# Offset planes of a deformable convolution: only their margins zeroed, the first pair of images convolved while the second is normed, the second pair's units turned between planes

## The chip, the cores and the metric

The kernel runs on one core of one Trainium2 chip. The metric is the device time of one execution in microseconds (us). TensorE (PE) multiplies matrices and turns tiles (a matmul with the identity), its weight loads have rows of their own (PEld); VectorE is DVE, ScalarE is ACT, GpSimd is POOL, and SyncE (SP) issues transfers.

## The reference, cut to what matters

The program is a network of four layers over `x` of shape 4 x 64 x 64 x 64 (images, channels, rows, columns). The change lies in the first half of the first layer, a deformable convolution: the channels are normed, a 3x3 convolution of the normed image gives 18 offsets per pixel, every pixel's nine taps are sampled bilinearly at places that the offsets move, and a second convolution mixes the samples.

```python
x = x + _L0_conv_ref(_ln_c(x), L0_conv_w_off, L0_conv_w_conv)
...
def _deform_forward(x, w_off, w_conv):
    offset = _offset_conv(x, w_off)          # 3x3, padding 1
    ...
    py = base_y.astype(x.dtype)[None] + dy
    px = base_x.astype(x.dtype)[None] + dx
    sampled = _bilinear_gather(x, py, px)
    return jnp.einsum('bckhw,ock->bohw', sampled, w_conv.reshape(O, C, K * K))
```

Behind it come a mixture of experts, a wavelet-like convolution, three expert-choice layers, a masked convolution and an attention. None of these is touched.

## The kernel before, in words

Tokens lie on partitions. `X` and `deform_normed` hold 128 tiles of 128 tokens by 64 channels. The four images are two pairs (`s`), and each pair is cut into 8 bands of 8 rows: a band of a pair is a unit, `u` from 0 to 15, units 0 to 7 being the first pair. A unit has four tiles by pixel parity, `q` = 0 to 3.

`deform_offsets` is one block, in which each engine runs its own list, in order, and waits for the others by semaphores:

- The norm (`layer_norm`) works in eight groups of two units, in two halves of four groups. DVE sums, ACT makes the mean, POOL subtracts it (`d_centred`), ACT squares, DVE sums again, ACT takes the root (`d_std`, once for each half), DVE inverts it and scales (`deform_normed`). A half is a pair of images.
- TensorE turns each unit (four transposes, `d_turned`, two buffers of PSUM in turn), and ACT copies it into `d_planes` with two instructions: for each pair, four parity planes of 32 x 32 pixels with a margin of one on each side, 34 x 34, with channels on partitions. The margins have to be zero.
- The convolution takes a plane of a pair at a time, eight in all (`n` = 0 to 7; 0 to 3 are the first pair): 18 matmul instructions, one for each tap and half of the plane, into one of two buffers `d_conv`. ACT copies the result out (`d_off_ch`), TensorE turns it back (`turn_back`, four transposes into `d_back`) behind the next plane, and ACT copies it into `off`, two instructions for each plane.
- When the first four planes are in `off`, DVE works out the sampling places and weights of the first pair (`Sampling.vector_steps`).
- SP issues zeros for the borders of a table in device memory, and then, when the first half is normed, 128 transfers that write the first pair into that table.

The block ends when all engines have reached its end. The next block, `deform_and_mix`, starts with the lists for all engines; there POOL issues 1152 gathers from the table (`g_corners`), one for each tile and tap, as soon as DVE has copied the first indices.

In the kernel before, POOL zeroes all of `d_planes` with one instruction behind its eight subtractions, ACT's first copy into the planes waits for it, and TensorE turns all 16 units before the first plane is convolved: it waits for all 32 copies.

Of the kernel before, what the change touches and what calls it, by code (L numbers as in the profile page):

```python
# [10 lines left out]
ACT = mybir.ActivationFunctionType  # L11
AX_X = mybir.AxisListType.X
ds = bass.ds
# [3 lines left out]
P = 128  # L17
PAIRS = B // 2
BANDS = 8
BAND = 8 * W  # L20
Q = 4
UNITS = PAIRS * BANDS
# [321 lines left out]
HH = H // 2  # L344
# [3 lines left out]
def planes_evac(act, planes, turned, turned_ready, planes_ready, s):  # L348

    with act.Fori(0, BANDS // 2) as gg:  # L350
        for r in range(2):
            act.wait_ge(turned_ready, gg * 2 + (s * BANDS + r + 1))
            for h in range(2):
                rows = planes[:, s, 2 * h:2 * h + 2, ds(gg * 8 + (r * 4 + 1), 4), 1:1 + HH]
                act.activation(rows, turned[:, r, 2 * h * P:2 * (h + 1) * P]
                               .rearrange("p (b i j) -> p b i j", b=2, i=4), ACT.Copy).then_inc(planes_ready, 1)


def turn_units(pe, k, ln, turned, turned_ready, evac_done, evacs=1):

    for u in range(UNITS):
        ln.wait_unit(pe, u)
        if u >= 2:
            pe.wait_ge(evac_done, evacs * (u - 1))
        for q in range(Q):
            mm = pe.transpose(turned[:, u % 2, q * P:(q + 1) * P], unit_tiles(ln.normed, u, q), k.ident[:])
        mm.then_inc(turned_ready, 1)  # L370
# [86 lines left out]
def deform_offsets(nc, k, w_off_dram, normed_buf, table, table_out, sampling, pos_y_dram, pos_x_dram, cell_dram):  # L457

    with ExitStack() as sems, ExitStack() as ctx:
# [21 lines left out]

        @block.sync
# [28 lines left out]
        @block.gpsimd  # L511
        def _(pool):
            ln.gpsimd_centre(pool)
            pool.memset(planes[:], 0.0).then_inc(planes_zero, 1)

        @block.scalar
        def _(act):
# [10 lines left out]
            def evacuate(s):  # L528
                act.wait_ge(planes_zero, 1)
                planes_evac(act, planes, turned, turned_ready, planes_ready, s)  # L530

            ln.scalar_squares(act, evacuate)
            for n in range(PLANES):
# [3 lines left out]
                if n:  # L537
                    offsets(n - 1)
            offsets(PLANES - 1)

        @block.tensor
        def _(pe):
            turn_units(pe, k, ln, turned, turned_ready, planes_ready, 2)
            pe.wait_ge(w_in, 16)
            pe.wait_ge(planes_ready, 2 * UNITS)
# [10 lines left out]
            for n in range(PLANES):  # L556
                s, q = n // Q, n % Q
                if n >= 2:

                    pe.wait_ge(off_ch_ready, n - 1)  # L560
                for t in range(K3):

# [8 lines left out]
                if n:  # L571
                    turn_back(n - 1)
            turn_back(PLANES - 1)
# [1859 lines left out]
```

## Time and profile before

| what | us |
|---|---|
| median of 3 runs (lowest, highest) | 3547.49 (3546.19, 3550.55) |
| profiled execution, its own time | 3547.87 |
| its span, first to last instruction | 3546.0 |
| around the span | 1.87 |
| block of the offsets, in the span | about 23 to 134 |
| block of the gathers, in the span | about 134 to 1617 |

The page of the profile gives busy times of 2969.1 us for PE (84% of the span), 2257.6 for DVE, 1209.4 for ACT and 1377.3 for POOL. They are averages over a dozen stages; what the change can move lies in the first 134 us.

### The profile page before, as it was taken

The page shows a single profiled execution, that of the slowest core. Times are in us where ns is not written, and L with a number is a line of the kernel's source. Part 1 is how long each engine was busy: PE and PEld are TensorE (multiplying, and loading weights), DVE is VectorE, ACT ScalarE, POOL GpSimd, SP SyncE. Part 2 cuts the span into 40 slices and gives each one's busy share as a digit, 9 for nine tenths or more (in the row PEclk, how much of TensorE's full clock was granted, in tenths as well). Part 3 has the DMA queues.
Part 4 walks back from the last instruction along what each step waited for, and adds up shares of the span by engine and source line. Part 5 has one row for each costly group of instructions (what it writes and reads, how often), then busy time and mean ns, then how long its engine had stood idle before and what let it go on. Part 6 is the DMA issues. An engine that isn't in the chain of part 4 may idle for free. (4 is left out here: it accounts for less than half of the span.)

```text
span 3546.0 us, 44002 instructions
## 1 busy us (share of the span) xinstructions
PE 2969.1 (84%) x16555; PEld 1932.0 (54%) x16555; DVE 2257.6 (64%) x3442; ACT 1209.4 (34%) x1770; POOL 1377.3 (39%) x1303
## 2 busy tenths in 40 slices
PE   5688888888888888886985585799999999999997
PEld 3377776767777777773654363244444444444445
DVE  4656666656666656566957776566666666666644
ACT  4011111111111111114534353555455455554444
POOL 2377777777777777765962201000000000000000
PEclk8888788888787888887997797699999999999998
DMA  4653333333333333330003011000000000000004
GB/s 126 136 148 104 105 105 105 104 105 104 104 105 104 105 104 105 105 90 10 0 0 64 0 32 28 1 1 1 1 1 1 1 1 1 1 1 1 1 1 104
DMA packets 147448, 196.07 MB, mean 55 GB/s; under 512 B 93540, under 2 KB 106822, under 8 KB 146823
## 3 DMA queue, kind: packets, MB, share of 16 engines
q0 software_dynamic: 55296, 151.07, 14.5%
q1 hardware_dynamic: 92039, 43.43, 5.2%
q8 instruction: 79, 1.29, 0.2%
q14 instruction: 34, 0.28, 0.0%
HBM read 172.90 MB, written 21.50 MB: 55 GB/s over the span
## 5 line engine op out<-in xcount | busy, mean ns | idle before, releaser
L657 POOL DMA_INDIRECT g_corners<-corner_table,g_index x1152 | 1096.0, 951 | 439.0 <-issue 350.6
L823 PE MATMUL g_turned<-ident,g_weighted 128*128 128x128 f32 (+1 forms) x5120 | 804.5, 329 | 156.0 <-DVE g_weighted L674 156.0
L823 PEld LDWEIGHTS g_turned<-ident,g_weighted 128*128 128x128 f32 (+1 forms) x5120 | 771.5, 232 | 224.3 <-DVE g_weighted L674 184.8
L2235 DVE TENSOR_REDUCE a_piece_max<-a_pieces 128x1 f32<-128x1024 f32 x492 | 602.0, 1224 | 360.6 <-PE a_pieces L2054 358.1
L2203 ACT ACTIVATE a_probs<-a_scores 128x1024 f32<-128x1024 f32 x512 | 503.5, 1021 | 582.3 <-PE a_scores L2130 581.7
L674 DVE TENSOR_TENSOR g_weighted<-g_corners,g_weight_now 128x2304 f32<-128x2304 f32 x128 | 327.0, 2554 | 301.3 <-DMA g_corners<-corner_table,g_index 288.6
L2086 PE MATMUL a_outs<-a_probs,a_value 128*64 128x512 f32 x2048 | 496.9, 606 | 0.0
L874 ACT ACTIVATE g_sample_t<-g_turned 128x512 f32<-128x512 f32 x128 | 76.4, 597 | 945.6 <-PE g_turned L823 945.6
L2040 POOL COPY a_value<-layer_normed 128x1008 f32<-128x1008 f32 x8 | 8.2, 1027 | 975.0 <-PE a_outs L2086 956.0
L2127 PE MATMUL a_scores<-a_query_hh,a_key 128*128 128x512 f32 x1024 | 317.9, 430 | 3.8 <-DVE a_query_hh L2246 1.9
L831 PE MATMUL g_product<-g_w_conv,g_sample_t 128*128 128x64 f32 (+1 forms) x1280 | 187.8, 284 | 107.6 <-ACT g_sample_t L876 107.6
L2086 PEld LDWEIGHTS a_outs<-a_probs,a_value 128*64 128x64 f32 x2048 | 124.5, 136 | 236.6 <-issue 229.1
L831 PEld LDWEIGHTS g_product<-g_w_conv,g_sample_t 128*128 128x128 f32 (+1 forms) x1280 | 161.6, 190 | 147.1 <-ACT g_sample_t L876 138.5
L2054 PE MATMUL a_pieces<-a_key,a_query_hh 64*128 64x512 f32 x984 | 222.8, 449 | 1.3 <-DVE a_piece_max L2235 1.3
L2127 PEld LDWEIGHTS a_scores<-a_query_hh,a_key 128*128 128x128 f32 x1024 | 174.6, 189 | 89.2 <-issue 48.3
L2054 PEld LDWEIGHTS a_pieces<-a_key,a_query_hh 64*128 64x128 f32 x984 | 92.3, 184 | 222.3 <-DVE a_piece_max L2235 211.7
L979 POOL TENSOR_TENSOR w_feats<-w_feats,w_scaled 128x1024 f32<-128x1024 f32 x80 | 188.7, 2361 | 26.7 <-ACT w_scaled L1011 21.1
L2130 PE MATMUL a_scores<-a_query_ll,a_key 64*128 64x512 f32 x1024 | 188.9, 447 | 0.0
L852 PE MATMUL m_expert_out<-m_experts,m_tok_t 65*128 65x512 f32 x256 | 152.5, 726 | 1.7 <-DVE m_scaled L745 1.7
L1272 POOL MEMSET e_inv_own<- 128x2 f32 x3 | 0.3, 99 | 359.1 <-POOLq L57 359.1
L2130 PEld LDWEIGHTS a_scores<-a_query_ll,a_key 64*128 64x128 f32 x1024 | 76.6, 185 | 94.2 <-issue 94.2
L748 DVE TENSOR_REDUCE m_mixed<-m_scaled 128x128 f32<-128x1024 f32 x64 | 122.8, 1918 | 2.2
(362 smaller groups left out, 3334.0 us busy)
## 6 DMA issues: line engine op xcount, KB each, us to landing
g_corners<-corner_table,g_index POOLq DMA_INDIRECT x1152, 2.7
corner_table<-deform_normed SPq DMA_DIRECT2D x256, 64.0 KB, 1.8
e_w<-in_L_ffn_weight_dram SPq DMA_DIRECT2D x3, 2080.0 KB
load_x<-in_x_dram SPq DMA_DIRECT2D x4, 1024.0 KB, 7.4
out_dram<-layer_normed SPq DMA_DIRECT2D x16, 256.0 KB, 2.1
e_sel<-in_sel_dram SPq DMA_DIRECT2D x3, 512.0 KB
w_proj<-in_proj_dram SPq DMA_DIRECT2D x1, 768.0 KB, 4.5
c_blocks<-in_conv_w_dram SPq DMA_DIRECT2D x1, 576.0 KB
```

The lines of the kernel that those rows point to most:

```text
L657: pool.indirect_dma_start(corners[r][:, t].rearrange("p k c -> p (k c)"), None, rows[s], bass.IndirectOffsetOnAxis(ap=index_now[r][:, t:t ...
L674: dve.tensor_tensor(weighted[s % 2][:].rearrange("p n (k c) -> p k n c", c=C), corners[s][:], wt, ALU.mult) .then_inc(weighted_ready, 1)
L823: mm = pe.matmul(turned[0:part, h * P:(h + 1) * P], weighted[s % 2][:, n, at], k.ident[:], start=(n == 0), stop=(n == 3))
L831: mm = pe.matmul(product[:, 0:C], sample_t[0:part, h, :], w_conv[0:part, h, :], start=(h == 0), stop=(h == 4))
L852: mm = pe.matmul(expert_out[:, t, :], tok_t[:, (2 * a + t) * P:(2 * a + t + 1) * P], experts[:], start=True, stop=True)
L979: pool.tensor_tensor(acc, acc, scaled[:, tap % 2, :], ALU.add).then_inc(pool_done, 1)
L2054: mm = pe.matmul(out[:, e, :], query_hh[own_half(e), at:at + P], keys, start=True, stop=True)
L2086: mm = pe.matmul(outs[e * C:(e + 1) * C, :], value[:, 2 * u + e, :], probs[:, g % 4, e, :], start=(u == 0), stop=(u == STEPS - 1), skip_gr ...
L2127: pe.matmul(scores[:, r, e, :], key[n % 2][:, tiles[r][e]], query_hh[:, at], start=True, stop=False)
L2130: mm = pe.matmul(scores[:, r, e, :], key[n % 2][own_half(e), tiles[r][e]], query_ll[own_half(e), at], start=False, stop=True)
L2203: act.activation(probs[:, u % 4], scores[:, u % 2], ACT.Exp).then_inc(probs_ready, 1)
L2235: dve.tensor_reduce(piece_max[:, a, h:h + 1], banks.rearrange("p e q -> p (e q)"), AX_X, ALU.max, negate=True).then_inc(done, 1)
```

## The change

Three edits in `deform_offsets`, and the loop of ACT's copies is written out.

1. POOL no longer zeroes all planes. Ahead of its subtractions it zeroes the margins alone, with four instructions: for each pair the top and bottom rows, and for each pair the left and right columns. TensorE waits for them, ahead of its first plane; ACT's copies do not.
2. TensorE turns units 0 to 7, waits for their 16 copies and convolves. ACT copies units 0 to 7 before it takes the second root (as it did), and then goes on to the planes' results.
3. Units 8 to 11 are turned behind plane 1 and units 12 to 15 behind plane 2, and ACT copies them there. Plane 4 waits for all 32 copies. Plane 3 is turned back inside plane 4, behind its second tap, and ACT copies it into `off` ahead of plane 4's result.

```diff
-def planes_evac(act, planes, turned, turned_ready, planes_ready, s):
-
-    with act.Fori(0, BANDS // 2) as gg:
-        for r in range(2):
-            act.wait_ge(turned_ready, gg * 2 + (s * BANDS + r + 1))
-            for h in range(2):
-                rows = planes[:, s, 2 * h:2 * h + 2, ds(gg * 8 + (r * 4 + 1), 4), 1:1 + HH]
-                act.activation(rows, turned[:, r, 2 * h * P:2 * (h + 1) * P]
-                               .rearrange("p (b i j) -> p b i j", b=2, i=4), ACT.Copy).then_inc(planes_ready, 1)
-
-
-def turn_units(pe, k, ln, turned, turned_ready, evac_done, evacs=1):
-
-
-
-
-    for u in range(UNITS):
+def turn_units(pe, k, ln, turned, turned_ready, evac_done, evacs=1, units=range(UNITS)):
+    for u in units:
         ln.wait_unit(pe, u)
         if u >= 2:
             pe.wait_ge(evac_done, evacs * (u - 1))
...
+        def units_behind(n):
+
+            return range(BANDS + 4 * (n - 1), BANDS + 4 * n) if n in (1, 2) else ()
...
         def _(pool):
+            for margin in (planes[:, :, :, 0:PADH:PADH - 1, :], planes[:, :, :, 1:1 + HH, 0:PADH:PADH - 1]):
+                for s in range(PAIRS):
+                    pool.memset(margin[:, s], 0.0).then_inc(planes_zero, 1)
             ln.gpsimd_centre(pool)
-            pool.memset(planes[:], 0.0).then_inc(planes_zero, 1)
...
-            def evacuate(s):
-                act.wait_ge(planes_zero, 1)
-                planes_evac(act, planes, turned, turned_ready, planes_ready, s)
-
-            ln.scalar_squares(act, evacuate)
+            def evacuate(units):
+                for u in units:
+                    act.wait_ge(turned_ready, u + 1)
+                    g = u % BANDS
+                    for h in range(2):
+                        rows = planes[:, u // BANDS, 2 * h:2 * h + 2, 4 * g + 1:4 * g + 5, 1:1 + HH]
+                        act.activation(rows, turned[:, u % 2, 2 * h * P:2 * (h + 1) * P]
+                                       .rearrange("p (b i j) -> p b i j", b=2, i=4), ACT.Copy).then_inc(planes_ready, 1)
+
+            def first_pair(h):
+                if h == 0:
+                    evacuate(range(BANDS))
+
+            ln.scalar_squares(act, first_pair)
             for n in range(PLANES):
                 act.wait_ge(conv_ready, n + 1)
 
                 act.activation(off_ch[:, n % 2, :], conv[:, n % 2, :], ACT.Copy).then_inc(off_ch_ready, 1)
-                if n:
+                if n == Q - 1:
                     offsets(n - 1)
+                    offsets(n)
+                elif n and n != Q:
+                    offsets(n - 1)
+                evacuate(units_behind(n))
             offsets(PLANES - 1)
...
         def _(pe):
-            turn_units(pe, k, ln, turned, turned_ready, planes_ready, 2)
+            turn_units(pe, k, ln, turned, turned_ready, planes_ready, 2, range(BANDS))
             pe.wait_ge(w_in, 16)
-            pe.wait_ge(planes_ready, 2 * UNITS)
+            pe.wait_ge(planes_zero, 2 * PAIRS)
+            pe.wait_ge(planes_ready, 2 * BANDS)
...
+                if n == Q:
+                    pe.wait_ge(planes_ready, 2 * UNITS)
                 for t in range(K3):
+                    if n == Q and t == 2:
+
+                        turn_back(n - 1)
...
                 mm.then_inc(conv_ready, 1)
-                if n:
+                if n and n != Q:
                     turn_back(n - 1)
+                turn_units(pe, k, ln, turned, turned_ready, planes_ready, 2, units_behind(n))
             turn_back(PLANES - 1)
```

On POOL, from the start of the block, the kernel before has this order:

```order
L511 UNCONDITIONAL_BRANCH
L114 ISA
L114 TENSOR_TENSOR d_centred<-X,d_mean 128x1024 x8
L514 MEMSET d_planes 128x9248
L459 UNCONDITIONAL_BRANCH
```

and the changed kernel this one:

```order
L500 UNCONDITIONAL_BRANCH
L504 MEMSET d_planes 128x4x2x34 x2
L504 MEMSET d_planes 128x4x32x2 x2
L114 ISA
L114 TENSOR_TENSOR d_centred<-X,d_mean 128x1024 x8
```

The zeroing moved from behind the subtractions to ahead of them, and shrank from 9248 elements on each partition to 2 x 272 and 2 x 256.

On TensorE, from the start of the block, the kernel before has all 64 transposes of the 16 units first, then two planes (36 matmuls), and from there a turning back and a plane by turns:

```order
L541 UNCONDITIONAL_BRANCH
L369 MATMUL d_turned<-ident,deform_normed 128x128 x64
L568 MATMUL d_conv<-d_planes,d_w_off 64x512 x36
L553 MATMUL d_back<-ident,d_off_ch 128x128 x4
L568 MATMUL d_conv<-d_planes,d_w_off 64x512 x18
```

The changed kernel has there:

```order
L354 MATMUL d_turned<-ident,deform_normed 128x128 x32
L578 MATMUL d_conv<-d_planes,d_w_off 64x512 x36
L558 MATMUL d_back<-ident,d_off_ch 128x128 x4
L354 MATMUL d_turned<-ident,deform_normed 128x128 x16
L578 MATMUL d_conv<-d_planes,d_w_off 64x512 x18
L558 MATMUL d_back<-ident,d_off_ch 128x128 x4
L354 MATMUL d_turned<-ident,deform_normed 128x128 x16
L578 MATMUL d_conv<-d_planes,d_w_off 64x512 x18
L558 MATMUL d_back<-ident,d_off_ch 128x128 x4
L578 MATMUL d_conv<-d_planes,d_w_off 64x512 x4
L558 MATMUL d_back<-ident,d_off_ch 128x128 x4
L578 MATMUL d_conv<-d_planes,d_w_off 64x512 x32
```

Half of the transposes moved behind planes 1 and 2, four units at each place, and plane 3 is turned back behind four matmuls of plane 4; the last row runs on from plane 4 into plane 5. The number of matmuls is the same.

## Rows read from the trace of the kernel before

**Rows 1.** The page, costliest groups: busy, mean ns, idle before and its releasers.
```profile
L657 POOL DMA_INDIRECT g_corners<-corner_table,g_index x1152 | 1096.0, 951 | 439.0 <-issue 350.6
```

**Rows 2.** Timeline, 131 to 137 us: start, duration, engine, line, [idle before, releaser].
```profile
131.25 0.46 DVE L440 CAST index<-i_at 128x576 int32<-128x576 f32 x1
...
133.27 0.47 ACT L524 ACTIVATE off<-d_back 128x144 f32<-128x144 f32 x2 [0.30 <-PE d_back L553]
...
134.58 0.39 DVE L775 COPY g_index<-index 128x9 int32<-128x9 int32 x4 [2.87 <-PEq L57]
...
135.62 1.15 POOL L657 DMA_INDIRECT g_corners<-corner_table,g_index  x1 [88.43 <-DVE g_index L775]
```

**Rows 3.** Timeline, 39 to 66 us.
```profile
39.38 7.81 POOL L514 MEMSET d_planes<- 128x9248 f32 x1
...
41.66 1.56 PEld L369 LDWEIGHTS d_turned<-ident,deform_normed 128*128 128x128 f32 x8 [20.87 <-DVE deform_normed L178]
...
47.49 1.22 ACT L355 ACTIVATE d_planes<-d_turned 128x256 f32 x4 [6.96 <-POOL d_planes L514]
...
56.73 1.57 PEld L369 LDWEIGHTS d_turned<-ident,deform_normed 128*128 128x128 f32 x8 [3.09 <-DVE deform_normed L178]
...
58.78 1.57 PEld L369 LDWEIGHTS d_turned<-ident,deform_normed 128*128 128x128 f32 x8 [0.48 <-issue]
...
62.11 0.66 ACT L355 ACTIVATE d_planes<-d_turned 128x256 f32 x2 [0.54 <-PE d_turned L369]
62.88 0.52 PEld L369 LDWEIGHTS d_turned<-ident,deform_normed 128*128 128x128 f32 x4 [0.48 <-issue]
...
65.32 0.23 PEld L568 LDWEIGHTS d_conv<-d_planes,d_w_off 128*64 128x64 f32 x4 [1.17 <-issue]
```

**Rows 4.** Timeline, 80 to 108 us.
```profile
80.97 0.42 PEld L553 LDWEIGHTS d_back<-ident,d_off_ch 128*128 128x128 f32 x4 [0.81 <-issue]
80.97 0.66 PE L553 MATMUL d_back<-ident,d_off_ch 128*128 128x128 f32 x4
...
81.56 7.96 PE L568 MATMUL d_conv<-d_planes,d_w_off 128*64 128x512 f32 x36
...
89.44 0.42 PEld L553 LDWEIGHTS d_back<-ident,d_off_ch 128*128 128x128 f32 x4 [0.81 <-issue]
...
107.59 0.76 DVE L415 TENSOR_TENSOR i_at<-off,i_pos_y 128x576 f32<-128x576 f32 x1 [47.50 <-ACT off L524]
```

**Rows 5.** POOL's timeline in the masked convolution, 1973 to 1979 us.
```profile
1974.34 2.57 POOL L1617 MEMSET c_planes<- 128x272 f32 x8
```

**Rows 6.** POOL's groups by shape: busy, mean ns of one.
```profile
L1617 POOL MEMSET c_planes<- 128x256 f32 x4 | 1.8, 454 | 0.0
L1617 POOL MEMSET c_planes<- 128x272 f32 x4 | 1.4, 338 | 0.0
```

**Rows 7.** Timeline, 20 to 25 us, the start of the block.
```profile
22.86 0.33 SPq L484 DMA_DIRECT2D d_w_off<-in_w_off_dram  x1
...
24.53 1.90 POOL L114 TENSOR_TENSOR d_centred<-X,d_mean 128x1024 f32<-128x1024 f32 x1 [24.09 <-ACT d_mean L122]
```

**Rows 8.** Stretches: length, busy (instructions) of PE, PEld, DVE, ACT, POOL, then granted clock.
```profile
56.50:62.50 6.00, 5.54 (x24) 4.44 (x24) 3.58 (x4) 3.04 (x10) 0.00 (x0) 0.50 0.58 124
...
65.00:134.00 69.00, 67.77 (x320) 24.20 (x320) 23.01 (x33) 8.62 (x25) 0.00 (x0) 1.00 0.41 87
```

**Rows 9.** The same columns, in the block of the gathers.
```profile
185.00:187.00 2.00, 0.09 (x1) 0.00 (x0) 2.00 (x1) 0.00 (x0) 1.63 (x2) 0.75 1.01 230
187.00:192.80 5.80, 5.62 (x26) 5.62 (x27) 0.68 (x4) 0.00 (x0) 4.35 (x5) 0.50 0.95 230
```

**Rows 10.** TensorE's weight loads in the masked convolution, units turned between planes.
```profile
2046.53 0.90 PEld L1828 LDWEIGHTS c_turned<-ident,layer_normed 128*128 128x128 f32 x8
```

**Rows 11.** The same stretch of the masked convolution, columns of Rows 8.
```profile
2045.00:2050.00 5.00, 5.00 (x30) 4.13 (x29) 4.01 (x8) 3.67 (x7) 0.00 (x0) 1.00 0.01 3
```

**Rows 12.** SP's issues, 105 to 142 us.
```profile
104.74 7.05 SPq L454 DMA_DIRECT2D corner_table<-deform_normed  x14
```

## The prediction

> **What bounds the kernel now.** The page's chain of work that ended last covers only the last few per cent of the span and says nothing of the stage that is changed. So I go from the page's costliest group to the stage that feeds it. That group is POOL's 1152 gathers. Each is busy 0.951 us; the idle time before them is 439.0 us, of which 350.6 is the pause that POOL itself makes between two issues (0.30 us each) [rows 1]. What is left, 88.4 us, is one single wait: the one ahead of the first gather [rows 1, 2]. From 135.62 us on POOL therefore issues gathers without waiting for anyone once, 0.951 + 0.304 = 1.255 us each, 1446 us in all. That block is as long as its gathers: start them earlier, and all that follows comes earlier by as much.
>
> Next I read in the timeline what holds the first gather. It waits for DVE's copy of the indices, which is the first thing that DVE does in the new block, and that waits for the block before to end: DVE's own list there ended at 131.71, ACT's at 133.74, and the copy starts at 134.58 [rows 2]. So the block of the offsets ends with the chain PE and ACT (the last plane, turned back and copied), and DVE is 2.0 us behind being the bound. SP has issued its last table write at 111.79 [rows 12], 22 us ahead.
>
> Then I follow PE's chain backwards. From the first convolution (its weight load at 65.32) to the last copy at 133.74 it is 68.42 us, in which TensorE is busy 67.77 of 69.00 at full clock [rows 2, 3, 8]: no slack, eight planes one behind the other. What stands ahead of 65.32 is the turning. Units 0 and 1 were turned from 41.66 on; then ACT's first copy waited until 47.49 for POOL's memset (39.38 and 7.81 long), and after the first pair TensorE waited for the second half of the norm until 56.73 [rows 3]. The second pair's eight units took from 56.73 to 65.32, 8.59 us. Neither wait nor the second pair is something that the first pair's planes need.
>
> **The change, part by part.**
>
> *The margins on POOL.* Four memsets of 272 and 256 elements. The masked convolution has the same two shapes, 338 and 454 ns each, and eight of them in one run took 2.57 us [rows 5, 6]: four take 1.3 us in a run, 1.6 by their single times. They stand ahead of the first subtraction, which waits for ACT's mean until 24.53 anyway; the other engines enter the block at about 22.9 [rows 7]. 22.9 + 1.3 to 1.6 = 24.2 to 24.5: hidden, cost 0, at most 0.1. If that cover went, each us would delay all eight subtractions, the root and the scaling behind them. The 7.81 us behind the subtractions go away.
>
> *The first pair.* TensorE's first transposes stay at 41.66, since what releases them (DVE's scaling) does not change. Without the wait for the memset ACT is free by then (idle since 47.49 - 6.96 = 40.53), so eight units go through as the second pair did in the kernel before, from a start at the same half clock: 8.59 us [rows 3, 8]. The first plane starts at 41.66 + 8.59 = 50.25 instead of 65.32, which is **15.07 earlier**. Should the clock rise sooner than in that stretch, a few units go at the full pace and up to 0.8 us more comes off.
>
> *ACT's second root* stands behind the first pair's copies as before, so the second half of the norm comes some us earlier with them. Even where it lay before, its first unit could be turned at 56.73 [rows 3], and now it is wanted at about 66.5: hidden by planes 0 and 1.
>
> *The second pair, between planes.* Two groups of four units, behind the turning back of planes 0 and 1. The trace of before shows no such group, so I build it. At full clock four transposes are 0.66 us [rows 4]; ACT's two copies take 0.66, and a load waits 0.11 behind the copy that frees its buffer (62.77 to 62.88) [rows 3]. With two buffers: units one and two at once; the third's loads at 0.66 + 0.05 + 0.66 + 0.11 = 1.48; the fourth a copy later, 2.14; its loads 0.42; the next plane's first load 0.17 behind (80.97 + 0.42 to 81.56 [rows 4]). That is **2.7 us a group, 5.4 for both**. ACT is free for it: its copy of plane 0's offsets ends before the first unit is turned. Bounds: at half clock four units took 58.78 + 1.57 + 0.17 - 56.73 = 3.79 [rows 3], 7.6 for both; in the masked convolution the loads of eight transposes between planes take 0.90 where nothing waits for copies [rows 10], which is 3.6 for the 32 of both groups. I take 5.4, near the middle and built from rows of these very instructions.
>
> *The turning back of plane 3* costs the same inside plane 4 as between two planes: a plane with one is 89.44 - 80.97 = 8.47 us [rows 4], and the number of turnings is the same. Plane 4's wait for 32 copies is long met. What it brings is an early `off`: plane 3 is turned back at about 50.25 + 15.65 (two planes) + 0.59 + 2.7 + 8.47 + 2.7 + 8.47 + 2.3 = 91.1, and DVE starts 1.2 later at 92.3 (before, 80.97 + 3 x 8.47 = 106.38 and 107.59 [rows 4]). Its 24.1 us (107.59 to 131.71 [rows 2, 4]) end at 116.4.
>
> *The sum.* 15.07 - 5.4 = 9.7 us. PE and ACT end the block at about 133.74 - 9.7 = 124.1; DVE (116.4) and SP (111.8, unchanged) are both ahead of that, so PE stays the bound, and the gathers start at about 126 instead of 135.62. The next block moves as a whole, the second pair's table writes and DVE's second sampling included, so nothing in it meets anything new. Against the profiled execution's own time, 3547.87 - 9.7 = 3538.2; the median of the runs lies 0.4 lower. I forecast **3538.0 us**. About 0.2%, 7.1 us, is what a measurement of this kernel can tell from no change.
>
> **Rivals.**
>
> *The clock falls in the groups* (chance 0.10). In the block of the gathers TensorE's clock fell within an idle stretch of 2.1 us, and then stayed at the half for some 5.8 us of work [rows 9]. A group has pauses of about half a us while TensorE waits for ACT. If they let the clock fall each time, the group runs at the half pace (1.1 more) and the work behind it for up to 6 us (3 more): twice 4.1 is 8.2, the gain is 1.5, and the time 3546.3. Against it: from 65 to 134 it stayed full through every turning back [rows 8], and in the masked convolution units turned between planes ran at 1.00 [rows 11].
> The Trainium skill, "TensorE: Matmul & The Clock Gate", section "A second HAM failure mode: psum-queue depth-cycling", has this very pattern as a danger: groups of matmuls that cycle through PSUM banks, with small idle times between them, make the clock swing between its two levels. By that rule it would be the 3546.3; the rows named just now speak against it for pauses as short as here.
>
> *Slower: the clock falls in the first group and stays low* (0.04). Planes 2 to 7 are six times 7.7 us of streaming, which at the half level would cost 46 us more: 3538 + 46 = 3584. It decides against the change from 9.7 us of full-clock work on that is done at the half level, a plane and a quarter. The rows of 65 to 134 speak against it, since TensorE is busy nearly all the time there [rows 8].
>
> *DVE becomes the bound* (0.05). If plane 3's offsets came no earlier than before, DVE would end at 131.7 as now, the gain would be 2.0 and the time 3545.9. It begins to matter when plane 3 reaches `off` after 100.0 (124.1 - 24.1); I have 92.3.
>
> *The change does not do what it says* (0.03): the first plane still starts late because the first pair waits for something else than the memset, or POOL's gathers stop being a row without waits. The time would be anywhere from 3540 to 3548.
>
> **How the numbers follow.** The forecast holds 0.78. Its own range comes from the group's bounds, 15.07 - 7.6 = 7.5 to 15.07 - 3.6 + 0.8 = 12.3 us of gain, 3535.6 to 3540.4, with about 1.5 us for the scatter of the runs: 3534 to 3542, which is the range. Of the forecast's 0.78 some 0.74 lie beyond 7.1 us. With 0.02 of the third and fourth rivals, faster is 0.76; within 0.2% is 0.19 (the first rival, most of the third and fourth, 0.04 of the forecast); slower 0.05.
>
> **What would show it.** In the profile after: memsets on POOL of 0.34 and 0.45 us ending before its first subtraction at about 24.5; ACT's first copy at about 43 with no wait for POOL; the first plane's load at 50.3; two groups of transposes between planes, 2.7 us each with a granted clock of 1.00; DVE's sampling from about 92; the first gather at about 126, and from there 1152 gathers with 0.30 us between them. The prediction is wrong if the clock shows 0.50 behind 66 us, if the first subtraction is late, or if the first gather comes early but POOL waits later.

## The result and the profile after

| | median us (lowest to highest, runs) | profiled execution: own time, span |
|---|---|---|
| before | 3547.78 (3543.19 to 3557.32, 20) | 3547.87, 3546.0 |
| after | 3541.14 (3528.54 to 3544.19, 20) | 3528.54, 3526.7 |

The ratio is 0.9974, with a 95% interval of 0.9966 to 0.9982: faster by 9.2 us of 3547.8, between 6.4 and 12.1. The profiled execution of after happens to be the fastest of its 20. Its span is 19.3 us below that of before, and only 10.35 of these lie ahead of the first gather; the last fences of this section show where the rest is.

The page's costliest group, after (answers to [rows 1]; busy, mean ns, idle before and its releaser):

```profile
L668 POOL DMA_INDIRECT g_corners<-corner_table,g_index x1152 | 1094.5, 950 | 436.2 <-issue 350.6
```

The row of gathers is what it was: the same 350.6 us of POOL's own pauses, and one wait, now 436.2 - 350.6 = 85.6 us. So the gain has to come from the time of the first gather, as the prediction had it.

The start of the block, after (timeline: start, duration, engine, line, [idle before, releaser]; answers to [rows 7]):

```profile
23.14 1.33 POOL L504 MEMSET d_planes<- 128x272 f32 x4 [22.70 <-POOLq L57]
...
24.80 1.90 POOL L114 TENSOR_TENSOR d_centred<-X,d_mean 128x1024 f32<-128x1024 f32 x1 [0.34 <-ACT d_mean L122]
```

The four memsets take 1.33 us and end at 24.47. POOL then still waits 0.34 us for ACT's mean: they are covered, with 0.34 to spare.

From the first transposes to the first plane, after (answers to [rows 3]):

```profile
41.93 1.57 PEld L354 LDWEIGHTS d_turned<-ident,deform_normed 128*128 128x128 f32 x8 [21.10 <-DVE deform_normed L178]
...
43.09 0.66 ACT L525 ACTIVATE d_planes<-d_turned 128x256 f32<-128x256 f32 x2 [2.28 <-PE d_turned L354]
43.86 1.57 PEld L354 LDWEIGHTS d_turned<-ident,deform_normed 128*128 128x128 f32 x8 [0.36 <-issue]
...
47.72 0.52 PEld L354 LDWEIGHTS d_turned<-ident,deform_normed 128*128 128x128 f32 x4 [0.36 <-issue]
...
50.05 0.23 PEld L578 LDWEIGHTS d_conv<-d_planes,d_w_off 128*64 128x64 f32 x4 [1.05 <-issue]
```

ACT's first copy no longer waits for POOL but for TensorE. Two units go through in 1.93 us (41.93 to 43.86, and three such steps to 47.72), where the second pair of before needed 2.05 (56.73, 58.78). The first plane begins 50.05 - 41.93 = 8.12 us behind the first transposes; before it was 65.32 - 41.66 = 23.66.

The first group of units between planes, after, and the starts of the next turning back and of DVE's sampling (answers to [rows 4]):

```profile
65.69 0.42 PEld L558 LDWEIGHTS d_back<-ident,d_off_ch 128*128 128x128 f32 x4 [0.81 <-issue]
...
66.08 0.91 PEld L354 LDWEIGHTS d_turned<-ident,deform_normed 128*128 128x128 f32 x8
...
67.61 0.97 PEld L354 LDWEIGHTS d_turned<-ident,deform_normed 128*128 128x128 f32 x8 [0.61 <-issue]
67.64 1.18 PE L354 MATMUL d_turned<-ident,deform_normed 128*128 128x128 f32 x8 [0.41 <-ACT d_planes L525]
...
68.75 0.20 PEld L578 LDWEIGHTS d_conv<-d_planes,d_w_off 128*64 128x64 f32 x4 [0.17 <-issue]
...
76.63 0.42 PEld L558 LDWEIGHTS d_back<-ident,d_off_ch 128*128 128x128 f32 x4 [0.81 <-issue]
...
91.22 0.76 DVE L400 TENSOR_TENSOR i_at<-off,i_pos_y 128x576 f32<-128x576 f32 x1 [35.89 <-ACT off L515]
```

From one turning back to the next it is 76.63 - 65.69 = 10.94 us, against 8.47 without a group [rows 4]: a group costs 2.47. TensorE stands still once in it, 0.41 us, until ACT has freed the first buffer.

The stretches around both groups, after (length, then busy time of PE, PEld, DVE, ACT, POOL with instructions, and the granted clock of TensorE; answers to [rows 8]):

```profile
65.50:69.00 3.50, 3.09 (x24) 2.33 (x24) 0.00 (x0) 2.94 (x10) 0.00 (x0) 1.00 0.61 130
76.50:80.00 3.50, 3.09 (x24) 2.33 (x24) 0.00 (x0) 3.00 (x10) 0.00 (x0) 1.00 0.60 130
```

The clock is at its upper level, 1.00, in both.

The end of the block, after (answers to [rows 2] and [rows 12]):

```profile
111.77 1.48 SPq L439 DMA_DIRECT2D corner_table<-deform_normed  x3
...
114.90 0.46 DVE L425 CAST index<-i_at 128x576 int32<-128x576 f32 x1
...
122.91 0.47 ACT L515 ACTIVATE off<-d_back 128x144 f32<-128x144 f32 x2 [0.29 <-PE d_back L558]
...
124.22 0.39 DVE L786 COPY g_index<-index 128x9 int32<-128x9 int32 x4 [8.86 <-PEq L57]
...
125.27 1.15 POOL L668 DMA_INDIRECT g_corners<-corner_table,g_index  x1 [85.55 <-DVE g_index L786]
```

The first gather is issued at 125.27 instead of 135.62. DVE's list ended at 115.36, 8.0 us ahead of ACT's at 123.38; in before it was 2.0 ahead. Measured from the first transposes, so that the start of the block drops out, the first gather comes after 125.27 - 41.93 = 83.34 us, before after 135.62 - 41.66 = 93.96: **10.62 us earlier**. This number is the one that the experiments below are compared by.

What lies behind the gathers, after:

```profile
1569.46 0.95 POOL L668 DMA_INDIRECT g_corners<-corner_table,g_index  x1 [0.30 <-issue]
1607.86 2.10 POOL L981 MEMSET w_half<- 128x576 f32 x4 [37.45 <-POOLq L57]
...
3453.95 1.28 ACT L257 ACT_TABLE_LOAD   x1 [5.96 <-PEq L57]
```

and the same places of before:

```profile
1581.23 0.94 POOL L657 DMA_INDIRECT g_corners<-corner_table,g_index  x1 [0.30 <-issue]
1619.61 2.08 POOL L970 MEMSET w_half<- 128x576 f32 x4 [37.43 <-POOLq L57]
...
3467.55 1.28 ACT L257 ACT_TABLE_LOAD   x1 [5.96 <-PEq L57]
```

The last gather and the next block come 11.8 us earlier: 10.35 from the first gather, 1.4 because the gathers themselves were a little shorter (1094.5 us busy instead of 1096.0). At the root of the last expert-choice layer it is 13.6, at the end 19.3. From that root to the end, after (length, busy time of the engines with instructions, clock of TensorE, as above):

```profile
3453.95:3526.70 72.75, 54.87 (x801) 41.06 (x801) 39.45 (x54) 39.73 (x77) 1.09 (x3) 0.90 0.50 127
```

and before:

```profile
3467.55:3546.00 78.45, 60.64 (x801) 44.62 (x801) 39.65 (x54) 39.95 (x77) 1.09 (x3) 0.83 0.46 118
```

The same 801 matmul instructions were busy 5.8 us longer in before, at a mean clock of 0.83 instead of 0.90, and the stretch is 5.7 us longer. The change touches nothing there, and a second profile of after (c0_after, below) keeps the gain at the first gather and not the rest: at the same root it is 10.5 us ahead of before (3457.09 against 3467.55), and its span is 3534.5. So of the 19.3 us some 10.6 belong to the change and 5.7 go with the clock of the last layer. The 1.4 of the gathers and the 1.8 between them and that root are not explained; among the kernels below the row of gathers scatters by more than 1.4. The interval of the ratio, 6.4 to 12.1 us, holds the 10.6.

### The profile page after: what moved, and what is told of

Read it like the earlier page. It is cut to its first block and busy times, and to the rows that moved or that the text cites. A ratio compares the mean times of both kernels' runs of the same rounds, so it can differ in the third digit from the quotient of the medians.

```text
span 3526.7 us, 43940 instructions
## 1 busy us (share of the span) xinstructions
PE 2960.4 (84%) x16555; PEld 1929.7 (55%) x16555; DVE 2258.3 (64%) x3442; ACT 1209.1 (34%) x1770; POOL 1369.5 (39%) x1306
## 5 line engine op out<-in xcount | busy, mean ns | idle before, releaser
L668 POOL DMA_INDIRECT g_corners<-corner_table,g_index x1152 | 1094.5, 950 | 436.2 <-issue 350.6
```

What stands on the lines that cost most here:

```text
L668: pool.indirect_dma_start(corners[r][:, t].rearrange("p k c -> p (k c)"), None, rows[s], bass.IndirectOffsetOnAxis(ap=index_now[r][:, t:t ...
```

## The experiments

Theory: the block is a chain on TensorE and ACT that begins with the first transposes, and each part of the change moves the first gather by what it takes off or puts on that chain. Main rivals: one of the two parts, the memset or the order of planes, does all of it; the early turning back of plane 3 is needed, since DVE would be the bound; the row of gathers gives the gain back.

All kernels compute the whole reference. e3, e4 and e8 were run and profiled once, so that only their traces are read. "Behind transposes" is the time from the first transposes' weight load to the first gather (for e6 and e7: to the seventh gather, which in before comes at 102.33 us and in after at 91.71), "gain" the difference to before. For a ratio, "us" is that share of the median of before in the same batch.

| kernel | median us (range, runs) | ratio to before [95%] | us by the ratio | behind transposes | gain |
|---|---|---|---|---|---|
| after | 3541.14 (3528.54 to 3544.19, 20) | 0.9974 [0.9966, 0.9982] | 9.2 [6.4, 12.1] | 83.34 | 10.62 |
| c0_after | 3541.43 (3534.58 to 3547.68, 12) | 0.9972 [0.9959, 0.9984] | 9.9 [5.7, 14.6] | 83.34 | 10.62 |
| e1_margins_only | 3544.10 (3537.70 to 3553.93, 12) | 0.9987 [0.9973, 1.0000] | 4.6 [0, 9.6] | 87.39 | 6.57 |
| e2_full_behind | 3543.24 (3535.82 to 3553.14, 12) | 0.9976 [0.9961, 0.9990] | 8.5 [3.6, 13.8] | 87.91 | 6.05 |
| e3_full_ahead | 3546.45 (one run) | | | 83.29 | (later start, see below) |
| e4_plane3_late | 3538.45 (one run) | | | 83.01 | 10.95 |
| e5_four_buffers | 3536.64 (3527.73 to 3546.80, 11) | 0.9959 [0.9945, 0.9973] | 14.6 [9.6, 19.5] | 80.71 | 13.25 |
| e6_early_gathers | 3534.93 (3529.40 to 3545.19, 8) | 0.9960 [0.9946, 0.9974] | 14.2 [9.2, 19.2] | 85.46 | 16.87 |
| e7_both | 3528.70 (3525.57 to 3542.56, 7) | 0.9948 [0.9930, 0.9966] | 18.5 [12.1, 24.8] | 84.69 | 17.64 |
| e8_rolled_copies | 3530.31 (one run) | | | 83.46 | 10.50 |

Every gain read from a trace lies in the interval of its ratio. The timed runs alone would not separate neighbours: most of these intervals overlap.

The gains of the kernels whose row of gathers is not cut in two are there unchanged at the 41st gather (10.63 in after, 13.24 in e5). Behind it the row is not of one length: from the 41st gather to the last it took between 1391.7 us (e3) and 1395.9 (e1), as between 7 (e2) and 22 (e1) of the 1152 gathers took over 1.1 us instead of 0.95. So at the last gather these single executions show other gains: 12.04 in after and c0_after, 4.62 in e1, 8.09 in e2, 12.38 in e5, 14.22 in e6 and 17.58 in e7. Whether this scatter belongs to a kernel or to an execution is not shown, and differences of a few us between kernels, as between e5 and after, are shown for the start of the row alone.

**c0_after** is the changed kernel again, beside e1, e2 and e3.

> The changed kernel, once more. Theory 1 (the whole gain lies ahead of the first gather): the first gather starts again at 125.3 us within 0.3, 10.3 earlier than before; what its time differs by beyond that from run to run lies in stages behind the gathers, where TensorE's clock rises earlier or later, and so its total should not repeat the 19.3 us by which the first profile's span was shorter: a profiled span of 3526 to 3543, a ratio of 0.9971 (10.3 of 3548) within about 0.0010. Rival (the change also quickens later stages): the span repeats 3527 within 2 us, and the ratio comes to about 0.9946.

Its end of the block:

```profile
125.22 1.15 POOL L668 DMA_INDIRECT g_corners<-corner_table,g_index  x1 [85.55 <-DVE g_index L786]
```

The first transposes were at 41.88, so the first gather comes 83.34 us behind them, to the digit what the first profile of after has. The stage repeats; what differs between executions lies behind it.

**e1_margins_only** zeroes the margins, but turns all 16 units before the first plane, as before.

```diff
         def units_behind(n):
-            return range(BANDS + 4 * (n - 1), BANDS + 4 * n) if n in (1, 2) else ()
+            return ()
...
             def first_pair(h):
-                if h == 0:
-                    evacuate(range(BANDS))
+                evacuate(range(h * BANDS, (h + 1) * BANDS))
...
-            turn_units(pe, k, ln, turned, turned_ready, planes_ready, 2, range(BANDS))
+            turn_units(pe, k, ln, turned, turned_ready, planes_ready, 2)
             pe.wait_ge(w_in, 16)
             pe.wait_ge(planes_zero, 2 * PAIRS)
-            pe.wait_ge(planes_ready, 2 * BANDS)
+            pe.wait_ge(planes_ready, 2 * UNITS)
...
```

Plane 3 is turned back behind plane 4, as in the kernel before.

> The margins alone: four small memsets ahead of the subtractions, ACT's copies without the wait, but all 16 units turned and copied ahead of plane 0, as before. Theory 1 (two waits were removed one behind the other, and each edit takes one of them): the first pair's copies end near 49.8 instead of 54.7, the second half of the norm comes 4.9 earlier with them, plane 0 starts at about 60.4 instead of 65.3, and the first gather at about 130.7, 4.9 before the kernel before; ratio about 0.9986. Rival (the memset was no part of the chain, since the second half of the norm or the table writes hold plane 0 back anyway): plane 0 at 65 and the first gather at 135.6, ratio 1.000.

TensorE's weight loads of the second pair in e1:

```profile
51.10 0.85 PEld L354 LDWEIGHTS d_turned<-ident,deform_normed 128*128 128x128 f32 x8 [2.98 <-DVE deform_normed L178]
...
58.60 0.23 PEld L570 LDWEIGHTS d_conv<-d_planes,d_w_off 128*64 128x64 f32 x4 [1.05 <-issue]
```

and the clock over two of these microseconds (columns as above):

```profile
51.00:52.00 1.00, 0.90 (x8) 0.85 (x8) 1.00 (x2) 0.21 (x1) 0.00 (x0) 1.00 0.63 133
...
53.00:54.00 1.00, 1.00 (x6) 1.00 (x6) 1.00 (x2) 0.33 (x3) 0.00 (x0) 0.50 0.62 134
```

The margins alone gain 6.57, more than the 4.9 expected. Of it 5.48 is the second pair's start (51.10 - 41.51 = 9.59 behind the first transposes, before 56.73 - 41.66 = 15.07): ACT's second root stands behind the first pair's copies, and those no longer wait for POOL. Not all of the 5.48 is that wait: e2 and after, which differ in the memset alone, put the first pair 12.68 - 8.12 = 4.56 apart. The other 0.92 is the copies written out (the root comes 12.92 us behind the first transposes in before, 12.45 in e2) and a clock that rose sooner in e1's first pair than in after's (1.00 against 0.50 in the stretch from 46 to 47 us; the root comes 7.44 us behind the first transposes in e1, 7.88 in after). The remaining 1.09 of the gain is the second pair itself, 58.60 - 51.10 = 7.50 us instead of 8.59: the copies written out again, and a clock that fell later. In e1, where the pair began at 51.10, it was 0.83 from 52 to 53 us and 0.50 from 53; in before, where it began at 56.73, it was 0.65 from 56 to 57 us and 0.50 from 57. The pauses ahead of the two pairs are nearly the same (2.98 and 3.09 us), so why the clock fell later in e1 stays open. That the order of planes does all is refuted; the timed ratio, whose interval ends at 1.0000, would not show it alone.

**e2_full_behind** keeps the order of after, but zeroes all planes behind the subtractions, and ACT's copies wait for that.

```diff
-            for margin in (planes[:, :, :, 0:PADH:PADH - 1, :], planes[:, :, :, 1:1 + HH, 0:PADH:PADH - 1]):
-                for s in range(PAIRS):
-                    pool.memset(margin[:, s], 0.0).then_inc(planes_zero, 1)
             ln.gpsimd_centre(pool)
+            pool.memset(planes[:], 0.0).then_inc(planes_zero, 1)
...
                 if h == 0:
+                    act.wait_ge(planes_zero, 1)
                     evacuate(range(BANDS))
...
```

> The order alone: the whole of the planes zeroed behind the subtractions as before (7.8 us, ACT's first copy waits for it until 47.5), but the first pair convolved first and units 8 to 15 turned behind planes 1 and 2. Theory 1: plane 0 starts at about 55.2 (first pair's copies end at 54.7), each group costs 2.5, and the first gather starts at 55.2 + 68.4 + 5.0 + 1.9 = 130.5, 5.1 before the kernel before; with the margins' 4.9 that makes up the 10.3 of both together. Ratio about 0.9986. Rival (the edits overlap: the pipelining hides the memset, so that it alone brings nearly everything): first gather near 126, ratio 0.9972.

ACT's first copy in e2:

```profile
46.87 1.22 ACT L523 ACTIVATE d_planes<-d_turned 128x256 f32<-128x256 f32 x4 [6.69 <-POOL d_planes L503]
```

The wait for POOL is back, and the first plane comes 53.98 - 41.30 = 12.68 us behind the first transposes. The order alone gains 6.05, where 5.1 was expected. With e1, which has no order, and after, which has both, this gives each part twice: the margins are worth 6.57 alone and 10.62 - 6.05 = 4.57 on top of the order; the order 6.05 alone and 10.62 - 6.57 = 4.05 on top of the margins. Neither is nothing and neither is all. They overlap by 2.0: the 1.09 of e1's second pair, which in after no longer stands ahead of the first plane, and the 0.92 that e1's first pair gained beyond the wait. So the 4.56 between e2 and after is the cleaner price of the memset's wait, near the 4.9 expected for it; e1's 6.57 also holds the written-out copies and the clock.

**e3_full_ahead** zeroes all planes ahead of the subtractions. It takes the cover off the memsets that the prediction costed at nothing.

```diff
-            for margin in (planes[:, :, :, 0:PADH:PADH - 1, :], planes[:, :, :, 1:1 + HH, 0:PADH:PADH - 1]):
-                for s in range(PAIRS):
-                    pool.memset(margin[:, s], 0.0).then_inc(planes_zero, 1)
+            pool.memset(planes[:], 0.0).then_inc(planes_zero, 1)
             ln.gpsimd_centre(pool)
...
```

> The changed kernel, but with the whole planes zeroed ahead of the subtractions in place of the margins: the cover of the memset taken away. Theory 1 (POOL's subtractions stand on the chain that releases the first transposes, one us for one us): the memset runs from 23.1 to 31.0, the first subtraction starts at 31.0 instead of 24.8, the first transposes at about 48.1 instead of 41.9, and the first gather at about 131.5, 6.2 later than in the changed kernel. Rival (the norm is bound by DVE's sums and ACT's squares, POOL has slack): the first transposes come less than 3 us later.

POOL, DVE and TensorE in e3:

```profile
22.73 7.80 POOL L502 MEMSET d_planes<- 128x9248 f32 x1 [22.28 <-POOLq L57]
30.57 14.91 POOL L114 TENSOR_TENSOR d_centred<-X,d_mean 128x1024 f32<-128x1024 f32 x8
...
44.45 0.55 DVE L158 RECIPROCAL d_rstd<-d_std 128x64 f32<-128x64 f32 x1 [0.35 <-ACT d_std L130]
...
46.62 1.57 PEld L354 LDWEIGHTS d_turned<-ident,deform_normed 128*128 128x128 f32 x8 [25.95 <-DVE deform_normed L178]
```

the root and its inverse in after:

```profile
38.40 0.26 ACT L130 ACTIVATE d_std<-d_vare 128x64 f32<-128x64 f32 x1
...
40.08 0.54 DVE L158 RECIPROCAL d_rstd<-d_std 128x64 f32<-128x64 f32 x1
```

Counted from the first memset, the first subtraction is 7.84 - 1.66 = 6.18 us later than in after, and the first transposes 23.89 - 18.79 = 5.10, where one us for one us was expected. The missing 1.1 was slack: in after DVE inverts the root 1.4 us after it is there (38.40 + 0.26 to 40.08), because its sums come first; in e3 it waits 0.35 us for the root. So each microsecond on POOL ahead of the subtractions delays the whole chain but for about 1.1. The memsets of after cost nothing only because they end in time.

**e4_plane3_late** turns plane 3 back behind plane 4, as the kernel before does.

```diff
-                if n == Q - 1:
-                    offsets(n - 1)
-                    offsets(n)
-                elif n and n != Q:
+                if n:
                     offsets(n - 1)
...
-                    if n == Q and t == 2:
-                        turn_back(n - 1)
...
-                if n and n != Q:
+                if n:
                     turn_back(n - 1)
```

> The changed kernel with plane 3 turned back behind plane 4, as every other plane, and copied into the offsets behind plane 4's result. Theory 1 (ACT and PE end the block at 123.4, DVE has slack): DVE starts its sampling at about 98 instead of 91.2 and ends it at about 122.2 instead of 115.4, just ahead of ACT, so the first gather stays at 125.3 within 0.3: the early turning back costs nothing and brings nothing here. Rival (DVE is the bound as soon as it starts late): the first gather comes several us later, up to 7.

DVE's first and last step of the sampling, and ACT's last copy, in e4:

```profile
96.66 0.76 DVE L400 TENSOR_TENSOR i_at<-off,i_pos_y 128x576 f32<-128x576 f32 x1 [41.92 <-ACT off L515]
...
120.36 0.46 DVE L425 CAST index<-i_at 128x576 int32<-128x576 f32 x1
...
122.34 0.47 ACT L515 ACTIVATE off<-d_back 128x144 f32<-128x144 f32 x2 [0.30 <-PE d_back L555]
```

DVE begins 5.4 us later and ends at 120.82, still 2.0 ahead of ACT at 122.81, and the first gather does not suffer: the 0.33 us by which it is earlier is the first pair's (49.47 - 41.69 = 7.78 instead of 8.12, with a clock of 0.78 in the stretch from 46 to 47 us, 0.50 there in after). The early turning back of plane 3, one part of the third edit, is worth nothing here; the rival in which DVE becomes the bound would need another 2 us of delay.

**e5_four_buffers** gives `d_turned` four buffers of PSUM, so that a group of four units waits for no copy.

```diff
-        if u >= 2:
-            pe.wait_ge(evac_done, evacs * (u - 1))
+        if u >= bufs:
+            pe.wait_ge(evac_done, evacs * (u - bufs + 1))
...
-        turned = ctx.enter_context(nc.psum_tensor("d_turned", [P, 2, BANK], F32))
+        turned = ctx.enter_context(nc.psum_tensor("d_turned", [P, 4, BANK], F32))
...
```

> The changed kernel with four PSUM buffers for turned units instead of two, so that the third and fourth unit of a group need not wait for ACT's copies. Theory 1 (a group costs 2.5 us because its second half waits for a copy): 16 transposes back to back take 1.8, the next plane starts 0.8 earlier behind each of the two groups, and the first pair, whose turning is then held up by nothing either, ends up to 0.7 earlier; the first gather starts at about 123.0, 2.3 before the changed kernel. Rival (the group is limited by TensorE's own loads and by ACT's copies that the next plane waits for): the first gather moves by less than 0.5. The time would be 2.3 of 3540, less than a measurement tells: the trace decides.

TensorE's loads in e5, the first pair and the first group:

```profile
48.07 0.23 PEld L578 LDWEIGHTS d_conv<-d_planes,d_w_off 128*64 128x64 f32 x4 [1.40 <-issue]
...
63.72 0.42 PEld L558 LDWEIGHTS d_back<-ident,d_off_ch 128*128 128x128 f32 x4 [0.81 <-issue]
64.11 1.78 PEld L354 LDWEIGHTS d_turned<-ident,deform_normed 128*128 128x128 f32 x16
...
73.94 0.31 PEld L558 LDWEIGHTS d_back<-ident,d_off_ch 128*128 128x128 f32 x3 [0.81 <-issue]
```

The 16 loads run without a pause; the period is 10.22, so a group costs 1.75 instead of 2.47, and the first pair takes 48.07 - 41.16 = 6.91 instead of 8.12. Together 2 x 0.72 + 1.21 = 2.65, and the first gather is 83.34 - 80.71 = 2.63 earlier than in after (2.3 expected). The waits for ACT's copies are what a group costs beyond its loads.

**e6_early_gathers** issues the first six gathers inside the block of the offsets, as soon as DVE has the first indices, since DVE is now 8 us ahead of ACT. To make room three scratch buffers of the sampling share one place.

```diff
+            dve.tensor_copy(first.index[:], sampling.index[:, 0, :]).then_inc(first.ready, 1)
...
+            pool.wait_ge(border_out, 16 * 4 * 2 * B)
+            pool.wait_ge(table_out[0], 16 * TABLE_DMAS)
+            pool.wait_ge(first.ready, 1)
+            for t in range(EARLY):
+                first.gather(pool, t)
...
```

The next block begins with the seventh.

> The changed kernel, with POOL's first six gathers moved into the block of the offsets: DVE copies the first tile's indices as soon as its sampling has ended (115.4), and POOL issues six of the 1152 gathers there when the first pair's table is written; buffers of the sampling steps are shared to make room for the tile. Theory 1 (POOL's row of gathers is what the block behind is as long as, and with the changed order DVE, at 115.4, and SP, at 113.3 with its table, are done 8 us before the block ends): the first gather starts at about 116.6, six are issued until about 124.2, and the last of the 1152 comes about 7.5 us earlier than in the changed kernel counted from the same start of the block. Ratio to the kernel before about 0.995. Rival (the table's last writes have not landed, or POOL's issues hold the block's end back): the six start after 120 or the block ends after 126, and less than 4 us are won.

The first and the sixth gather, the hand-over and the seventh in e6:

```profile
116.24 1.15 POOL L2359 DMA_INDIRECT g_corners<-corner_table,g_index  x1 [76.77 <-DVE g_index L501]
...
122.71 0.95 POOL L2359 DMA_INDIRECT g_corners<-corner_table,g_index  x1 [0.30 <-issue]
...
126.64 0.32 DVE L804 COPY g_index<-index 128x9 int32<-128x9 int32 x3 [11.30 <-PEq L58]
...
127.14 1.30 POOL L2359 DMA_INDIRECT g_corners<-corner_table,g_index  x1 [3.49 <-POOLq L58]
```

The first gather comes when it was expected (116.24; 116.6 forecast). The seventh is 6.25 us earlier than in after, not 7.5: POOL is done at 123.66, and the next block's first instruction on DVE comes 2.98 us later, where in after it comes 0.84 us behind ACT's end (123.38 to 124.22). Why a block that ends with a gather hands over so late stays open; that the block waits for the last gather to land (2.7 us from issue to landing, the page's median) would be of that size, but no run tests it. Nor do the 6.25 us last: from the seventh gather to the 41st e6 needs 44.70 us and after 43.24, and at the 41st e6 is 4.8 us ahead of after. Behind the start of a block some gathers are slower than the usual 0.95 us. In after two such (1.20 and 1.28 us) are among the first six; in e6 the second to sixth all take 0.95, and 1.30, 1.28 and 1.28 come from the seventh on. Why is not shown.

**e7_both** is e5 and e6 in one.

> Four buffers and the early gathers together. Theory 1: DVE starts its sampling about 1.5 earlier, POOL's six gathers start at about 115.1, and the block ends at about 122.7, held by POOL's six gathers now; the seventh gather at about 123.5, so that both together win about 9 us on the changed kernel; ratio to the kernel before about 0.9945. Rival (the two overlap, because POOL's gathers hold the block's end where PE would have come earlier): about the 7.5 us of the early gathers alone.

Its DVE copy, first gather and seventh:

```profile
112.87 0.17 DVE L501 COPY g_index<-index 128x9 int32<-128x9 int32 x1
...
115.48 1.15 POOL L2359 DMA_INDIRECT g_corners<-corner_table,g_index  x1 [76.02 <-DMA corner_table<-deform_normed]
...
126.37 1.30 POOL L2359 DMA_INDIRECT g_corners<-corner_table,g_index  x1 [3.48 <-POOLq L58]
```

It is the fastest version in the trace, 17.64 us ahead of before at the seventh gather where after is 10.62 (16.22 and 10.63 at the 41st), and its median is the lowest of all. Its interval ends at 0.9966, where that of after begins; against e5 and e6 the timed runs don't tell it apart. The seventh gather is 7.02 us earlier than in after, less than the 9 expected and than the 6.25 + 2.63 of its parts. The releaser says why: DVE's index is there at 113.04, and 0.91 later, as in e6, would be 113.95, but now the last write of the table is what the first gather waits for, until 115.48. That is 1.5 of the 1.9 that are missing; the rest is e7's first pair, which took 7.30 us instead of e5's 6.91. The rival named ahead of the run came out too: POOL's sixth gather ends the block at 122.89, and ACT's last copy had ended at 120.90. SP's writes are what the first gather waits for next.

**e8_rolled_copies** puts ACT's copies of the first pair back into a loop, the one thing in the diff that the prediction left without a cost.

```diff
                 if h == 0:
-                    evacuate(range(BANDS))
+                    with act.Fori(0, BANDS // 2) as gg:
+                        for r in range(2):
+                            act.wait_ge(turned_ready, gg * 2 + (r + 1))
...
```

> The changed kernel with ACT's copies of the first pair in a loop again, as in the kernel before, where every copy has register instructions ahead of it. Theory 1 (what the sum missed at the first pair, 8.12 us measured for 8.59, is this loop): ACT's copy of a second unit ends later, TensorE's pair of units comes every 2.05 us at half clock instead of 1.93, and plane 0 starts about 8.5 us behind the first transposes. Rival (the 0.47 come from the clock, which rises at another point of the row): pairs every 1.93 and plane 0 at 8.1, as in the changed kernel.

TensorE's loads in e8:

```profile
41.46 1.57 PEld L354 LDWEIGHTS d_turned<-ident,deform_normed 128*128 128x128 f32 x8 [20.98 <-DVE deform_normed L178]
...
43.51 1.57 PEld L354 LDWEIGHTS d_turned<-ident,deform_normed 128*128 128x128 f32 x8 [0.48 <-issue]
...
49.70 0.23 PEld L584 LDWEIGHTS d_conv<-d_planes,d_w_off 128*64 128x64 f32 x4 [1.17 <-issue]
```

Two units take 2.05 us again, with a pause of 0.48 instead of 0.36, as in the kernel before [rows 3]. The loop costs 0.12 us for each two units. The whole pair took 8.24, not the 8.5 expected nor the 8.59 that before's second pair had: in this execution the clock rose about 2 us earlier (0.78 in the stretch from 46 to 47 us, 0.50 there in after).

## Why the prediction was right, and where its sizes were off

- **What bounds the kernel.** Right. The first gather's 10.35 us are there at the last one, which comes 11.8 earlier. e1 to e5 move the first gather by what they move on the chain of TensorE and ACT, and by nothing else. That the row is always equally long was too simple: from the first gather to the last it is 1443.3 us (e3) to 1447.6 (e1).
- **The margins at nothing.** Right: 1.33 us, ended 0.34 ahead of what POOL waits for. e3 shows that it was the cover.
- **The first pair, 8.59 and so 15.07 earlier.** Mis-sized: 8.12 measured, 15.54 earlier. The prediction took the stretch of the second pair, whose copies ran in a loop, and passed over the one edit that takes the loop away, although the change's text names it. Three times 0.12 and 0.11 at the end are the 0.47; e8 shows the 0.12.
- **A group at 2.7, 5.4 for both.** Mis-sized: 2.47 and 4.93. The model inside the group held: from its first load (66.08) to the next plane's (68.75) it is 2.67, with the third unit's load at 1.53 where 1.48 was built. But the prediction set it behind the whole 0.59 of a turning back, which already holds the pause of 0.17 ahead of a plane, and counted that pause again at the group's end: 0.59 + 2.7 = 3.29 against 68.75 - 65.69 = 3.06.
- **Both errors have one sign**, 0.47 + 0.47 = 0.94: the chain gained 10.62 and not 9.7.
- **Plane 3 early, DVE at 92.3, ended at 116.4.** 91.22 and 115.36. Of the 1.1 by which DVE began earlier, 0.2 is the first plane's earlier start and 0.5 the two groups; the rest is the 2.3 that the prediction gave plane 4's first matmuls without a row, and that measured 90.02 - 88.15 = 1.87. That the early turning back costs nothing is right; e4 shows that it also brings nothing.
- **SP unchanged at 111.8.** Off by 1.5: its last write was issued at 113.25. It had 10 us of room, so nothing followed; in e7 it has none.
- **The first gather at about 126.** 125.27.
- **The rival that the clock falls in the groups** is refuted: 1.00 in both groups, with the one pause of 0.41 us in each. The Trainium skill, "TensorE: Matmul & The Clock Gate", section "A second HAM failure mode: psum-queue depth-cycling", describes groups that cycle through PSUM banks with small idle times and a clock that swings; this case's trace does not show it at such a pause. DVE as the bound was 8.0 us off (2.0 in e4).
- **The time.** 3541.1 lies in the range of 3534 to 3542, 3.1 above the forecast. The chain gained more than forecast and the median less: the median moved by 6.6, the ratio says 9.2. The range allowed 1.5 us for the scatter of the runs, when three runs, 4.4 apart, were known; twenty runs of one kernel spread over 14 to 16. A median can move by some us on that alone, so that it was in part luck that this one stayed inside the range, 0.9 from its end. Here the trace tells the size of the effect better than the median.

## What to carry to other kernels

When a long row of instructions that never wait follows a block, the block's last chain is the gain: read it backwards to its first wait, and ask of each piece whether the first consumer needs it. When a piece is priced by a row from elsewhere, compare how the two are written (a loop, the pause that a row already holds), since the row's price includes that. An engine brought well ahead of the end, as DVE here, is worth something only when work is moved up to it (e6), and then the next transfer in line becomes the bound (e7).

## What the runs showed of the hardware that was not expected

- A block whose last work is an indirect gather on POOL is followed by the next block's first DVE instruction 2.98 us (e6) and 2.97 us (e7, 122.89 to 125.86) later; when ACT's copy is the last, 0.84 us (after).
- ACT's copies in a loop take 0.12 us more for each two units than the same copies written out (e8, after), all of it in TensorE's pause ahead of the next loads.
- The mean granted clock in a late layer differs between executions with the same 801 matmul instructions there: 0.83 (before) and 0.90 (after), 5.7 us apart.
- Single gathers of the row take over 1.1 us instead of 0.95, 7 of them in e2 and 22 in e1, and the whole row is 1443.6 us long in e2 and 1447.6 in e1.
- After a pause of 2.98 us in e1 TensorE still had its upper clock for the next eight transposes, and fell to 0.50 during the following ones, while it was working. After one of 3.09 us in before it was at 0.50 from 57 us on, 0.3 us after work had begun again.
